# A group-norm and top-k patch kernel on one core: another order of ScalarE's pieces within a tile's step

## The chip, the cores and the metric

The kernel runs on one core of a Trainium2 chip. The metric is the device time of one execution in microseconds; lower is better.

## The reference

The input x has 4 images of 256 channels of 256 x 256 pixels, in float32. It is group-normalised (32 groups of 8 channels, no weights). Each channel's picture is then cut into 8 x 8 patches of 32 x 32 pixels. A score is computed for each patch: half the mean gradient magnitude plus half the mean magnitude. At each of the 64 places the 128 channels with the largest scores keep their normalised patch, the other 128 give zero. The result is x plus that.

```python
s = W_GRAD * _grad_mag(x) + W_ACT * jnp.abs(x)          # x is the normalised one here
sp = s.reshape(n, C, nh, P, nw, P).mean(axis=(3, 5)).reshape(n, C, num_patches)
order = jnp.argsort(-sp, axis=1)
ranks = jnp.argsort(order, axis=1)
mask = (ranks < k).astype(x.dtype)                      # k = 128 of 256 channels
out = x * mask                                          # per patch
...
x = x + _L0_conv_ref(_gn(x))
```

`_grad_mag` is the sum of the absolute central differences across and down, with zeros beyond the picture's edge.

## The kernel before

**Tiles.** The input lies as 64 tiles of 128 partitions x 8192 values (4 MB each): 16 channels x 8 bands of patches are the partitions, the 8 patches of a band lie one after the other in a row. Image 0 is tiles 0 to 15, image 1 tiles 16 to 31, and so on. A ring of four buffers holds the tiles. SP issues the loads (line 457) and stores each tile unchanged to the output (line 461), since half of the patches leave as they came. The kept patches are written again later, in normalised form.

**A step.** The main loop of each engine takes one tile per step. I number the steps by the tile. The engines do different parts and signal each other through semaphores:

- DVE (`step`): statistics of the next tile in four quarters (line 697) and their aggregate (700), eight `larger` operations for the gradient across (719), reductions of what POOL made (`end_columns` 726, `columns_at_edge` 730) and of TensorE's border (735), and the sums of the tile before (756), for which it waits until ScalarE has done that tile's last `v`.
- TensorE: differences down for patches 0 to 4 into three PSUM buffers (lines 537 and 539), the border rows, and the mean over a group (510), which waits for DVE's aggregate and stands ahead of patch 4.
- POOL: differences down for patches 5 to 7 (`difference`, line 320, two buffers), end columns (333), edge columns (343 to 347), and, for a block of four patch places of the image before, the gather of the kept patches (`gather_block`, line 357) and their scatter to the output (`scatter_block`, line 372). Both are indirect DMAs, four per block.
- ScalarE (`sums_of`): absolute sums. It works through a list of pieces, written by hand.

**ScalarE's pieces.** `p0` to `p2` take POOL's differences (line 653); `v0` to `v4` take TensorE's (659); `a0` to `a7` sum |x - mean| of a patch (666); `o0` to `o3` scale and shift the four gathered patches of a block (`finish_place`, line 623). `o0` waits for the gather; `o3` signals `finished`, for which the scatter waits. There are three lists: `ORDER_FIRST` for image 0 (no `o`), `ORDER_RANKING` for tiles 16, 32 and 48, during which the image before is ranked, and `ORDER` for the 45 others.

**Which block when.** In step k POOL scatters the block that ScalarE finished in step k-1 and gathers the block that ScalarE finishes in step k+1. There are three sets of slots, so the gather of step k waits until the scatter of step k-1 has landed. POOL's queue in an ordinary step of images 1 to 3, in this order:

```python
                if n >= 2:
                    scatter_block(n - 2)
                wait_loaded(pool, tile)
...
                    if n >= 0:
                        gather_block(n)
                    difference(tile, 0)
                    end_columns(tile)
                    difference(tile, 1)
                    columns_at_edge(tile)
                    difference(tile, 2)
```

Difference 2 of a tile needs the buffer of difference 0, so it waits for `p0`. SP loads tile k+3 once tile k-1 is done with, its `v4` included (lines 453 to 456). In the last step of an image (`last_step`, t == LAST) POOL also computes the spread and the scales of all groups, and DVE then ranks. After the last tile the remaining blocks of image 3 are gathered, finished and scattered in a loop of their own.

Of the kernel before, what the change touches and what calls it, by code (L numbers as in the profile page):

```python
# [67 lines left out]
ROUNDS = KEPT // 8  # L68

ORDER_FIRST = "p0 a0 v0 a1 p1 a2 v1 a3 a4 p2 v2 a5 a6 v3 a7 v4".split()  # L70
ORDER = "o0 a0 o1 v0 o2 a1 o3 p0 a2 v1 a3 p1 a4 v2 a5 a6 v3 p2 a7 v4".split()
ORDER_RANKING = ("p0 v0 a0 p1 a1 p2 a2 p3 a3 p4 a4 p5 a5 v1 p6 a6 p7 a7 p8 v2 p9 o0 p10 o1 v3 o2 o3 v4"
                 .split())

# [39 lines left out]
def groupnorm_patch_topk(nc: bass.Bass, x: bass.AP, out: bass.AP):  # L114

    ctx = ExitStack()
    with ctx:
# [498 lines left out]
        def _(act):  # L616
# [22 lines left out]
            def sums_of(tile, steps, n=None):  # L639

                r = tile % RING
                buffer = ring[r]
                assert steps[-1] == f"v{PE_DOWN - 1}"
                if tile >= RING:
                    act.wait_ge(recorded, tile - RING + 1)
                for one in steps:
                    kind, k = one[0], int(one[1:])
                    if kind == "p":
                        m = placed_until(tile) + k
                        direction, w = placed(tile)[k]  # L650
                        act.wait_ge(place_ready, m + 1)
                        v = place[m % PLACES][:]
                        nc.scalar.activation(v, v, ACT.Abs, accum_out=sums[r][:, direction, w:w + 1])\  # L653
                            .then_inc(place_free, 1)
                    elif kind == "v":
                        m = PE_DOWN * tile + k
                        act.wait_ge(vertical_ready, m + 1)
                        v = vertical[m % 3][:, 0:INSIDE]
                        nc.scalar.activation(v, v, ACT.Abs, accum_out=sums[r][:, DOWN, k:k + 1])\  # L659
                            .then_inc(vertical_free, 1)  # L660
                    elif kind == "a":
                        if k == 0:
                            act.wait_ge(minus_mean_ready, tile + 1)
                        if tile or k:
                            act.wait_ge(centred, COLS * tile + k)
                        nc.scalar.activation(thrown[:], patch(buffer, k), ACT.Abs, bias=record[r][:, 2:3],  # L666
                                             accum_out=sums[r][:, CENTRED, k:k + 1]).then_inc(centred, 1)
                    elif n is not None:
                        finish_place(n, k)

            act.wait_ge(constants, CONSTANTS)
            for tile in range(ALL_TILES):
# [5 lines left out]
                else:  # L678
                    sums_of(tile, ORDER if image else ORDER_FIRST, n)
            for n in range(STREAMED - 1, ALL_BLOCKS):  # L680
# [261 lines left out]
```

## Time and profile before

| | |
|---|---|
| median of 2 runs | 2191.16 us (2188.93 to 2193.39) |
| profiled execution | 2193.39 us, span 2192.2 us |
| busy, share of the span: DVE / ScalarE / TensorE / POOL | 84% / 66% / 64% / 60% |
| DMA | 777.02 MB, mean 354 GB/s |
| ScalarE pieces `p` / `v` / `a` / `o` | 216 / 320 / 512 / 256 instructions |
| indirect DMAs, gathers / scatters | 256 / 256 |

The profile is of one execution. Times are microseconds from the start of its span, unless marked ns. A busy share is a mean over stages that have different limits. An idle time is given with what ended it, where the semaphores tell.

### The profile page before, as it was taken

To read this page: it belongs to the slowest core of one execution; us is meant where nothing else is said; L and a number is where in the kernel's file an instruction comes from. 1 tells how busy PE (TensorE), PEld (TensorE's weight loads), DVE (VectorE), ACT (ScalarE), POOL (GpSimd) and SP (SyncE) were. 2 spreads that over 40 slices of the span, in tenths; PEclk is the share of its full clock that TensorE was granted. 3 is DMA by queue.
4 is the path that set the end of the run, shared out by engine and by line. 5 is a ranking of instruction groups with operands and counts; after the bars stand their busy time and mean duration, and the time that the engine had idled before them with its cause. 6 is when DMAs were issued, how large, how long until landed. Compare 5 with 4: busy or idle time off the path is not lost.

```text
span 2192.2 us, 15457 instructions
## 1 busy us (share of the span) xinstructions
PE 1401.2 (64%) x3503; PEld 698.8 (32%) x3503; DVE 1849.2 (84%) x3133; ACT 1443.8 (66%) x2377; POOL 1316.9 (60%) x1052
## 2 busy tenths in 40 slices
PE   5877777767477766676577768775776868640000
PEld 2443333333233333333233333342333434320000
DVE  8999999979599899989779989989999999976000
ACT  4666666669387776778396777769767677741343
POOL 4533333357386666678376676777756667544476
PEclk9898888878788878897788879887888978875555
DMA  9999999659899999988989999946979997318887
GB/s 403 393 403 400 401 405 422 236 243 387 368 398 421 420 420 419 375 343 339 418 352 424 422 405 418 413 182 254 422 304 383 419 419 302 143 73 325 339 304 260
DMA packets 94556, 777.02 MB, mean 354 GB/s; under 512 B 17656, under 2 KB 17656, under 8 KB 76032
## 3 DMA queue, kind: packets, MB, share of 16 engines
q1 hardware_dynamic: 20736, 536.88, 59.0%
q0 software_dynamic: 73728, 239.17, 28.7%
q8 instruction: 27, 0.44, 0.1%
q14 instruction: 65, 0.53, 0.1%
HBM read 427.82 MB, written 402.65 MB: 379 GB/s over the span
## 4 chain that ended last, share of the span: by engine, by line
DVE 52%; issue 15%; POOL 14%; DMA 12%; PE 2%; ACT 2%; DVEq 2%; POOLq 1%; SPq 0%
DVE larger L719 20%; DVE stats L697 16%; DMA out_dram<-slots,rows 7%; POOL slots L357 4%; POOL out_dram L372 4%; DVE end_sums L743 3%; POOL place L320 3%; DVE sums L746 2%; DMA slots<-in_x_dram,rows 2%; DVEq L687 2%; DMA ring<-in_x_dram 2%; DVE scratch L834 1%; DVE largest L832 1%; DVE scratch L835 1%; DMA out_dram<-ring 1%
## 5 line engine op out<-in xcount | busy, mean ns | idle before, releaser
L537 PE MATMUL vertical<-ring,plus 128*128 128x512 f32 (+1 forms) x1280 | 711.3, 640 | 88.3 <-ACT vertical L659 87.5
L719 DVE SCALAR_TENSOR_TENSOR larger<-ring 128x960 bf16<-128x960 f32 x488 | 718.6, 1509 | 20.2
L539 PE MATMUL vertical<-ring,minus 128*128 128x512 f32 (+1 forms) x1280 | 679.1, 615 | 0.0
L697 DVE BATCH_NORM_STATS2 stats<-ring 128x6 f32<-128x512 f32 x1024 | 625.0, 678 | 15.5 <-DMA ring<-in_x_dram 12.0
L320 POOL TENSOR_TENSOR place<-ring 128x960 f32<-128x960 f32 x192 | 440.0, 2293 | 257.1 <-ACT place L653 227.6
L666 ACT ACTIVATE thrown<-ring,record 128x1024 bf16<-128x1024 f32 x512 | 581.9, 1136 | 3.3 <-DVE record L708 0.8
L659 ACT ACTIVATE vertical<-vertical 128x960 f32<-128x960 f32 x320 | 304.2, 951 | 365.4 <-PE vertical L539 364.8
L623 ACT ACTIVATE slots<-slots,offset,factor 128x1024 f32<-128x1024 f32 x256 | 309.6, 1229 | 327.5 <-DMA slots<-in_x_dram,rows 169.2
L357 POOL DMA_INDIRECT slots<-in_x_dram,rows x256 | 274.6, 1073 | 209.3 <-DMA out_dram<-slots,rows 100.7
L537 PEld LDWEIGHTS vertical<-ring,plus 128*128 128x128 f32 x1280 | 266.4, 216 | 353.7 <-issue 258.2
L539 PEld LDWEIGHTS vertical<-ring,minus 128*128 128x128 f32 x1280 | 268.6, 210 | 319.8 <-issue 319.8
L372 POOL DMA_INDIRECT out_dram<-slots,rows x256 | 281.7, 1100 | 111.5 <-issue 74.5
L510 PE MATMUL rank_bank<-record,averager 128*128 128x1 f32 x128 | 35.0, 342 | 419.5 <-DVE record L700 413.2
L333 POOL TENSOR_TENSOR ends<-ring 128x512 f32<-128x512 f32 x61 | 95.1, 1558 | 242.8 <-DVE sums L730 242.8
L653 ACT ACTIVATE place<-place 128x960 f32<-128x960 f32 x216 | 213.6, 989 | 25.9 <-POOL place L320 25.9
L510 PEld LDWEIGHTS rank_bank<-record,averager 128*128 128x128 f32 x128 | 30.9, 295 | 463.9 <-DVE record L700 437.3
L743 DVE SCALAR_TENSOR_TENSOR end_sums<-means,end_sums 128x8 f32<-128x8 f32 x61 | 103.2, 1691 | 6.0 <-issue 0.4
L666 ACT ACTIVATION_READ_ACCUMULATOR thrown<-ring,record 128x1 f32 x512 | 96.1, 188 | 0.0
L343 POOL TENSOR_TENSOR edges<-ring 128x448 f32<-128x448 f32 x64 | 90.2, 1409 | 0.0
L520 PE MATMUL border_bank<-ring,plus 128*128 128x512 f32 x128 | 65.4, 592 | 0.0
L746 DVE SCALAR_TENSOR_TENSOR sums<-maxima,end_sums 128x8 f32<-128x8 f32 x61 | 57.5, 943 | 4.5
L659 ACT ACTIVATION_READ_ACCUMULATOR vertical<-vertical 128x1 f32 x320 | 59.4, 186 | 0.0
(102 smaller groups left out, 969.4 us busy)
## 6 DMA issues: line engine op xcount, KB each, us to landing
ring<-in_x_dram SPq DMA_DIRECT2D x63, 4096.0 KB, 16.5
out_dram<-ring SPq DMA_DIRECT2D x51, 4096.0 KB, 27.9
out_dram<-ring SPq DMA_DIRECT2D x14, 2048.0 KB, 12.5
out_dram<-in_x_dram SPq DMA_DIRECT2D x12, 2048.0 KB, 56.7
ring<-in_x_dram SPq DMA_DIRECT2D x4, 1024.0 KB, 7.8
slots<-in_x_dram,rows POOLq DMA_INDIRECT x256
out_dram<-slots,rows POOLq DMA_INDIRECT x256
```

The lines of the kernel that those rows point to most:

```text
L320: made = nc.gpsimd.tensor_tensor(out_place[:], v[:, 2 * PATCH:], v[:, 0:INSIDE], ALU.subtract)
L357: nc.gpsimd.indirect_dma_start(slot(n, j), None, x_rows, bass.IndirectOffsetOnAxis(ap=row, axis=0), bounds_check=ROWS - 1, oob_is_err=Fals ...
L372: nc.gpsimd.indirect_dma_start(out_rows, bass.IndirectOffsetOnAxis(ap=row, axis=0), slot(n, j), None, bounds_check=ROWS - 1, oob_is_err=Fa ...
L537: nc.tensor.matmul(v[:, first:end], plus[:], xs[:, first + 2 * PATCH:end + 2 * PATCH], start=True, stop=False)
L539: done = nc.tensor.matmul(v[:, first:end], minus[:], xs[:, first:end], start=False, stop=True)
L623: done = nc.scalar.activation(slot(n, j), slot(n, j), ACT.Identity, scale=factor[:, q:q + 1], bias=offset[:, q:q + 1])
L653: nc.scalar.activation(v, v, ACT.Abs, accum_out=sums[r][:, direction, w:w + 1])\
L659: nc.scalar.activation(v, v, ACT.Abs, accum_out=sums[r][:, DOWN, k:k + 1])\
L666: nc.scalar.activation(thrown[:], patch(buffer, k), ACT.Abs, bias=record[r][:, 2:3], accum_out=sums[r][:, CENTRED, k:k + 1]).then_inc(cent ...
L697: nc.vector.bn_stats(stats[:, k, :], buffer[:, k * BN:(k + 1) * BN])
L719: nc.vector.scalar_tensor_tensor(out=larger[w % 2][:].rearrange("p (r c) -> p r c", r=PATCH), in0=xs[:, w, :, 2:], scalar=0.0, in1=xs[:, w ...
L743: nc.vector.scalar_tensor_tensor(out=end_sums[:], in0=means[r][:], scalar=-2.0 * (BN // 2), in1=end_sums[:], op0=ALU.mult, op1=ALU.add)
```

## The change

The list `ORDER` is written anew. It has the same 20 pieces.

```diff
-ORDER = "o0 a0 o1 v0 o2 a1 o3 p0 a2 v1 a3 p1 a4 v2 a5 a6 v3 p2 a7 v4".split()
+ORDER = "p0 a0 v0 a1 p1 a2 o0 v1 a3 a4 o1 p2 v2 a5 o2 a6 v3 o3 a7 v4".split()
```

Without its `o` pieces the new list is `ORDER_FIRST`. Nothing else of the kernel differs; the order of the other engines' work is as it was.

## Rows read from the trace of the kernel before

**Rows 1.** The page, busy us (share of the span) x instructions.

```profile
PE 1401.2 (64%) x3503; PEld 698.8 (32%) x3503; DVE 1849.2 (84%) x3133; ACT 1443.8 (66%) x2377; POOL 1316.9 (60%) x1052
```

**Rows 2.** By stretch: length, PE, PEld, DVE, ACT, POOL busy (x), clock, DMA share, GB/s.

```profile
501.00:935.00 434.00, 303.38 (x731) 149.73 (x732) 391.15 (x614) 302.76 (x504) 277.73 (x212) 0.83 0.97 400
1006.00:1440.00 434.00, 308.32 (x732) 150.97 (x733) 394.19 (x614) 303.76 (x504) 287.87 (x215) 0.84 0.98 404
1510.00:1922.00 412.00, 302.86 (x732) 150.19 (x733) 401.60 (x614) 303.56 (x504) 274.05 (x214) 0.85 0.85 343
```

**Rows 3.** ACT's timeline (start, duration, instruction, idle before): steps 17, 19, 20, 31, 33, 47, 49, 49, 63.

```profile
501.49 1.23 ACT L623 ACTIVATE slots<-slots,offset,factor 128x1024 f32<-128x1024 f32 x1
...
587.59 1.24 ACT L623 ACTIVATE slots<-slots,offset,factor 128x1024 f32<-128x1024 f32 x1 [30.80 <-issue]
...
609.16 1.23 ACT L623 ACTIVATE slots<-slots,offset,factor 128x1024 f32<-128x1024 f32 x1
...
935.92 1.23 ACT L623 ACTIVATE slots<-slots,offset,factor 128x1024 f32<-128x1024 f32 x1
...
1006.74 1.23 ACT L623 ACTIVATE slots<-slots,offset,factor 128x1024 f32<-128x1024 f32 x1
...
1440.43 1.23 ACT L623 ACTIVATE slots<-slots,offset,factor 128x1024 f32<-128x1024 f32 x1
...
1510.96 1.23 ACT L623 ACTIVATE slots<-slots,offset,factor 128x1024 f32<-128x1024 f32 x1
...
1517.52 0.95 ACT L659 ACTIVATE vertical<-vertical 128x960 f32<-128x960 f32 x1 [3.06 <-PE vertical L539]
...
1922.51 1.23 ACT L623 ACTIVATE slots<-slots,offset,factor 128x1024 f32<-128x1024 f32 x1
```

**Rows 4.** POOL's timeline, steps 60 and 61: scatters, gathers, differences.

```profile
1818.08 1.77 POOL L372 DMA_INDIRECT out_dram<-slots,rows  x1 [0.15 <-issue]
...
1830.13 2.27 POOL L320 TENSOR_TENSOR place<-ring 128x960 f32<-128x960 f32 x1
...
1842.73 3.00 POOL L320 TENSOR_TENSOR place<-ring 128x960 f32<-128x960 f32 x1 [4.96 <-ACT place L653]
1845.89 1.03 POOL L372 DMA_INDIRECT out_dram<-slots,rows  x1 [0.16 <-issue]
...
1856.12 2.23 POOL L320 TENSOR_TENSOR place<-ring 128x960 f32<-128x960 f32 x1
```

**Rows 5.** ACT's timeline in step 27: a `p`, an `a`, a `v`, an `a`.

```profile
823.60 0.99 ACT L653 ACTIVATE place<-place 128x960 f32<-128x960 f32 x1
...
824.58 1.13 ACT L666 ACTIVATE thrown<-ring,record 128x1024 bf16<-128x1024 f32 x1
...
825.71 0.95 ACT L659 ACTIVATE vertical<-vertical 128x960 f32<-128x960 f32 x1
...
826.69 1.14 ACT L666 ACTIVATE thrown<-ring,record 128x1024 bf16<-128x1024 f32 x1
```

**Rows 6.** Timelines of ACT and POOL behind the last tile: four `o`, then a scatter.

```profile
1944.08 4.62 ACT L623 ACTIVATE slots<-slots,offset,factor 128x1024 f32<-128x1024 f32 x4
...
1949.49 0.96 POOL L372 DMA_INDIRECT out_dram<-slots,rows  x1 [4.34 <-ACT slots L623]
```

**Rows 7.** DVE's timeline in step 61.

```profile
1855.79 7.48 DVE L743 SCALAR_TENSOR_TENSOR end_sums<-means,end_sums 128x8 f32<-128x8 f32 x1
```

**Rows 8.** POOL's timeline in step 19: the first gather.

```profile
568.10 1.13 POOL L357 DMA_INDIRECT slots<-in_x_dram,rows  x1 [21.21 <-DMA out_dram<-slots,rows]
```

**Rows 9.** Timelines of POOL and DVE in step 31: the spread, the copy of the scores.

```profile
934.28 0.23 POOL L381 TENSOR_TENSOR spread<-records 128x16 f32<-128x16 f32 x1 [4.01 <-DVE records L751]
...
963.67 0.40 DVE L808 COPY scratch<-rank_bank 64x240 f32<-64x240 f32 x1 [4.52 <-PE rank_bank L549]
```

**Rows 10.** Waits of the whole span: total us, times, longest.

```profile
ACT slots L623 <- DMA slots<-in_x_dram,rows: 169.2, 16, 35.9
...
POOL slots L357 <- DMA out_dram<-slots,rows: 100.7, 12, 21.2
```

## The prediction

> **What bounds the kernel now.** I began with the page's table of busy times: no engine is full, the vector engine (DVE) is nearest with 84% [rows 1]. The table by stretches, cut at the steps in which the changed list is used, tells more. In images 1 and 2 the DMA engines are busy 0.97 and 0.98 of the time at 400 and 404 GB/s; in image 3, some of whose tiles were copied earlier, DMA falls to 0.85 and DVE fills 401.6 of 412 us [rows 2]. So before the change the transfers set the pace in two images and DVE in the third, and ScalarE (ACT, about 303 us of 434) and GpSimd (POOL, about 280) seem to have room. The change moves work on one of these two, so the question is not how busy they are but what waits for whom around them.
>
> The time stamps of the first `o` of a step (ScalarE, line 623) give the pace. Step 17 starts at 501.5, step 31 at 935.9: 434.4 us for 14 steps, 31.0 each. Steps 33 to 47 take 1440.4 - 1006.7 = 433.7, again 31.0 each; steps 49 to 63 take 1922.5 - 1511.0 = 411.5, 29.4 each [rows 3]. In images 1 and 2 part of this is one large wait near the start. In image 1 steps 17 to 19 take 609.2 - 501.5 = 107.7, and the 11 after them 326.7, 29.7 each.
>
> **What the change does.** No instruction is added or removed. ScalarE works on the same 20 pieces per tile, in another order. The four `o` pieces (the scale and shift of gathered patches) stood at places 1, 3, 5 and 7; now they are at 7, 11, 15 and 18. `p0`, at place 8 before, is now first. It applies to 45 steps: 15 per image in images 1 to 3.
>
> Two things hang on these places. First, POOL opens step k+1 with the scatter of the block that ScalarE finished in step k: it waits for `finished`, so for `o3` of step k. Behind that wait in POOL's queue stand four scatters, the wait for the tile, four gathers, and only then difference 0 of tile k+1. Second, `p0` of step k+1 needs that difference. Before, the ring had room: `o3` ended about 8 us into a step, and `p0` was behind it. POOL's difference 2 (line 320), which waits for `p0`, is what it does right ahead of the scatters [rows 4]. Now `o3` is late, `p0` is first, and between the two lies all of POOL's block: a closed ring through every step.
>
> **The length of the ring.** ScalarE from the start of `p0` to the end of `o3`. Start to start, a `p` takes 824.58 - 823.60 = 0.98 us, an `a` 825.71 - 824.58 = 1.13, a `v` 826.69 - 825.71 = 0.98 [rows 5]. Four `o` in a row take 4.62, so 1.13 each and 1.23 for the last [rows 6]. The new list has ahead of `o3` three `p`, four `v`, seven `a` and three `o`: 3 x 0.98 + 4 x 0.98 + 7 x 1.13 + 3 x 1.13 + 1.23 = 19.4 us.
>
> From the end of `o3` to the first scatter, where the scatter really waits for it: the four `o` end at 1944.08 + 4.62 = 1948.70 and the scatter starts at 1949.49: 0.8 us [rows 6].
>
> From the first scatter to the end of difference 0: in step 61, 1856.12 + 2.23 - 1845.89 = 12.5; in step 60, 1830.13 + 2.27 - 1818.08 = 14.3 [rows 4]. Those are near the shortest and the longest of the steps in which no gather waits for a landing. I take the middle, 13.4.
>
> With 0.1 for the signal back to ScalarE (an estimate: the wait of the opposite sense, `p0` to difference 2, shows no more than that) the ring is 19.4 + 0.8 + 13.4 + 0.1 = 33.7 us. That is above 31.0, above 29.7 and above 29.4, so the ring becomes the bound, and neither the transfers nor DVE.
>
> **What could be late besides.** ScalarE's rest of a step, `a7` and `v4`, is 2.1 us and lies beside POOL's block. `v4` needs TensorE, whose mean waits for DVE's statistics; DVE ends them soon after POOL's `ends`, the instruction right behind difference 0, so `v4` is ready long before place 20. DVE waits for `v4` of tile k in its own step k+1 (line 755), until 19.4 + 2.1 = 21.5 us into ScalarE's step k. Then it has four `larger` and a quarter of the statistics to do before it waits for POOL's next `ends`, over 12 us later. That is well under half of its 391.15 / 14 = 27.9 us per step [rows 2], so it keeps slack. SP issues the load of tile k+4 when `v4` of tile k is done. That is one step of the ring later each time, and its transfer has two steps to land. The DMA work of a step, 31.0 x 0.97 = 30 us, fits in 33.7. These are all covered, and what they would cost uncovered is below.
>
> One contention must be weighed. At 1855.79 DVE's instruction on 8 elements (line 743) takes 7.48 us, while POOL runs its element-wise operations back to back from 1856.12 [rows 7]. In the new order such a stall falls where DVE waits for POOL anyway, so I cost it at nothing. Uncovered, DVE's 27.9 us per step would grow to at most 35.4, which is 1.7 over the ring. The Trainium skill, "SBUF — State Buffer", section "Who interferes with whom", says that DVE and GpSimd share a port pair as an exclusive lock, and the one that comes second is blocked fully. The trace agrees (7.48 us for 8 elements); by that rule alone, with every stall on the path, a step would be 35.4 and not 33.7.
>
> **The sum.** Image 1. Its start has a wait of its own: in step 19 the gather waits 21.2 us until the scatter of step 18 has landed and goes at 568.10, and `o0` waits until 587.59 for the gather of step 18 [rows 3, 8]. DMA is full there, so I leave both moments in place at best. Then step 19's `o3` ends at 587.6 + 13.1 (19.4 less the 6.3 of the six pieces ahead of `o0`) = 600.7, and `p0` of step 20 comes 14.3 later at 615.0, against 609.2: +6. At worst the scatter of step 18, which is issued some 9 us later than before, also lands later: about +14. I take +10. The 11 steps after that: 11 x 33.7 - 326.7 = +44. Together +54.
>
> Image 2 has the same start and the same 14 steps (433.7 against 434.4): +55.
>
> Image 3 has no such wait. Step 49 started at 1511.0 with `o0`, and its `v0` waited until 1517.5 for TensorE [rows 3]. With `v0` third the step counts as begun at 1517.5 - 2.1 = 1515.4, +4.4; then 14 x 33.7 = 471.8 against 411.5, +60.3. Together +65.
>
> The steps in which the ranking starts (31, 47, 63): before, POOL's spread started at 934.28 after 4.0 us of waiting for DVE, and DVE copied the scores at 963.67, 29.4 later, which is 27.8 after the step's first piece. Now DVE is ahead, the spread starts together with `p0`, and it is 29.3 after the first piece: +1.5 each, +4.5 [rows 3, 9]. Image 0, the ranked steps and the tail behind the last ranking use other lists and keep their length.
>
> Sum: 54 + 55 + 65 + 4.5 = 178. The profiled execution took 2193.4 (span 2192.2), so 2371.7; the median of the runs is 2.2 below it: 2370 us, 8.1% more than before.
>
> **The rivals.**
> - The ring, but with waits for landings on it. Twelve gathers waited 100.7 us in all for scatters to land [rows 10]. POOL had room for much of that; on the ring nothing covers it. About 40 us lie in the two starts that I have counted, so 60 more: 2430. For it: scatters took over 35 us to land when DMA was full. Against it: at 33.7 per step DMA is busy only 0.89, so backlogs shrink. The Trainium skill, "DMA: Bandwidth & Descriptors", section "Queues, rings and completion order", says that each DMA engine takes turns between queues packet by packet, so large loads ahead can hold a scatter; that favours this rival, and no row here shows the order of the packets. Chance 0.13.
> - No measurable change: the ring does not close, as POOL's block is shorter than I think. With 19.4 + 0.9 fixed it has to be 10.7 or less to keep 31.0; the shortest seen is 12.5. Time 2191. Chance 0.05.
> - Faster: gathers get more time. ScalarE waited 169.2 us for gathered blocks [rows 10] (about 70 of it in the tail), and now does 6.3 us of other work before it needs one. It decides if POOL's wait for `o3` costs nothing, which needs the same short block. Then images 1 and 2 can drop to what DMA needs, 0.03 and 0.02 of 434, 22 us, and image 3 to DVE's 401.6, 10 us: 2191 - 32 = 2159. Chance 0.04, and only half of that is over 2%.
> - Forecast as summed: 0.78.
>
> **Range.** Lower end: block 12.5 in all 36 steps, -0.9 x 36 = -32, starts at +6 and no cost at the rankings, -12: about 2325. Upper end: landings on the ring, 2430 (block 14.3, or DVE's stalls uncovered in half the steps, ends at about 2400 within it). A measurement of this kernel tells about 2% from no change. Slower by over 2%: 0.91; within: 0.07; faster: 0.02.
>
> **What the profile would show.** Ring right: steps of 33 to 35 us in images 1 to 3, nearly equal; ScalarE idle about 12 us right before `p0`, released by POOL's difference; POOL's first scatter released by ScalarE's `slots`, with some 10 us of idle; DMA share near 0.9; DVE's idle time put down to POOL's `ends` (line 333). The sum is wrong if steps stay at 31 (ring not closed), if gathers wait long for landings (rival one), or if DVE has no idle time (its stalls on the path).

## The result and the profile after

The changed kernel takes 2411.02 us (median of 2 runs, 2410.64 to 2411.4) against 2191.16: a ratio of 1.1004, with a 95% interval of 1.0955 to 1.1052. Ratios here and below come from the runs of a kernel's faster state alone, so they are not exactly quotients of the medians. The time lies in the forecast range, 41 us above the forecast of 2370. The profiled execution took 2417.5 us, its span is 2416.4, 224 more than the span before.

The page after, first busy us (share of the span) x instructions, then the chain that ended last, by engine:

```profile
PE 1427.4 (59%) x3503; PEld 692.3 (29%) x3503; DVE 1695.0 (70%) x3133; ACT 1446.0 (60%) x2377; POOL 1279.3 (53%) x1052
...
ACT 32%; DVE 21%; POOL 19%; issue 19%; DMA 4%; PE 3%; POOLq 1%; DVEq 1%; another core or an unknown queue 0%; SPq 0%; ACTq 0%
```

The work is the same, and DVE even needs 154 us less than in [rows 1]. So all of the loss is waiting. The waits of the whole span after (total, times, longest):

```profile
POOL out_dram L372 <- ACT slots L623: 601.5, 50, 22.1
ACT place L653 <- POOL place L320: 590.1, 57, 38.3
...
DVE end_sums L726 <- POOL ends L333: 225.7, 36, 8.5
...
POOL newton L383 <- issue: 55.7, 3, 39.7
```

The first two are the ring, seen from both sides: POOL's scatter waits for ScalarE's last `o`, and ScalarE's `p0` waits for POOL's difference. Both were small before: 36.4 us in 4 waits and 25.9 us in 4. The last line is one that I did not expect.

By stretches of equal steps, as in [rows 2] (length, PE, PEld, DVE, ACT, POOL busy, clock, DMA share, GB/s):

```profile
504.00:988.00 484.00, 313.97 (x738) 147.72 (x738) 343.76 (x618) 303.37 (x504) 262.31 (x210) 0.84 0.89 359
1102.00:1579.00 477.00, 309.97 (x733) 146.61 (x731) 343.41 (x610) 303.42 (x504) 265.60 (x211) 0.84 0.90 363
1666.00:2142.00 476.00, 310.06 (x733) 146.28 (x731) 341.22 (x606) 303.41 (x504) 264.59 (x211) 0.84 0.74 292
```

DMA fell from 0.97 and 0.98 to 0.89 and 0.90, and DVE from 401.6 to 341.2 us in image 3. No resource sets the pace any more. The three images, so unlike before, now take nearly the same time.

One turn of the ring, in step 25 and 26. ScalarE's timeline (start, duration, instruction, idle before and what ended it): `p0` of step 25, `o3` of step 25, `p0` of step 26.

```profile
785.41 1.00 ACT L653 ACTIVATE place<-place 128x960 f32<-128x960 f32 x1 [12.02 <-POOL place L320]
...
803.76 1.23 ACT L623 ACTIVATE slots<-slots,offset,factor 128x1024 f32<-128x1024 f32 x1
...
819.11 1.00 ACT L653 ACTIVATE place<-place 128x960 f32<-128x960 f32 x1 [12.01 <-POOL place L320]
```

POOL's timeline in between: the first scatter, the second of the four gathers, difference 0 of tile 26.

```profile
805.82 1.02 POOL L372 DMA_INDIRECT out_dram<-slots,rows  x1 [13.00 <-ACT slots L623]
...
812.35 1.83 POOL L357 DMA_INDIRECT slots<-in_x_dram,rows  x1 [0.31 <-issue]
...
816.81 2.21 POOL L320 TENSOR_TENSOR place<-ring 128x960 f32<-128x960 f32 x1
```

From `p0` to the end of `o3`: 803.76 + 1.23 - 785.41 = 19.6 us. To the scatter: 805.82 - 804.99 = 0.8. To the end of difference 0: 816.81 + 2.21 - 805.82 = 13.2. To `p0`: 0.1. Together 33.7 us, the forecast value, and 29 of the 42 steps in the three stretches take just that (33.7, to a tenth).

Where the 224 us are, by the start of the first piece of steps 17, 31, 33, 47, 49 and 63 (before: [rows 3]; after: 503.65, 988.40, 1102.30, 1579.66, 1666.39 and 2142.37):

| stretch | before | after | difference |
|---|---|---|---|
| up to step 17 | 501.5 | 503.7 | +2.2 |
| steps 17 to 31 | 434.4 | 484.7 | +50.3 |
| 31 to 33, with a ranking | 70.8 | 113.9 | +43.1 |
| 33 to 47 | 433.7 | 477.4 | +43.7 |
| 47 to 49, with a ranking | 70.5 | 86.7 | +16.2 |
| 49 to 63 | 411.5 | 476.0 | +64.5 |
| 63 to the end | 269.7 | 274.0 | +4.3 |

The ring accounts for 158.5. The rankings' stretches were to cost little, and cost 59.

**What happened in step 31.** POOL's timeline after, step 31 (the same place as in [rows 9]): difference 0, then the spread, in three instructions with a drain between them.

```profile
986.10 2.21 POOL L320 TENSOR_TENSOR place<-ring 128x960 f32<-128x960 f32 x1
988.26 0.23 POOL L381 TENSOR_TENSOR spread<-records 128x16 f32<-128x16 f32 x1
1028.23 0.22 POOL L383 TENSOR_TENSOR newton<-spread 128x16 f32<-128x16 f32 x1 [39.74 <-issue]
```

The spread starts as difference 0 ends, 0.1 us from `p0` (988.40), as I had said. Then POOL stands for 39.7 us in a `drain` of the program (line 382), and with it TensorE's variance, DVE and the ranking. Before, the same place cost 2.1 us, and 2.8 in the images after; in step 47 it is 12.6 us now and in step 63 3.3. The excess is 37.6 + 9.8 + 0.5 = 48 us.

What is under way meanwhile is told by the queues. First the profile after, from 988 to 1020 us (queue: packets, MB, share of 16 engines):

```profile
DMA packets 834, 13.52 MB, mean 423 GB/s; under 512 B 116, under 2 KB 116, under 8 KB 465
## 3 DMA queue, kind: packets, MB, share of 16 engines
q1 hardware_dynamic: 417, 12.09, 87.6%
q0 software_dynamic: 417, 1.43, 11.0%
```

Then the profile before, from 928 to 937 us, around its own spread (GB/s in 40 equal slices of 0.225 us; queue as above):

```profile
GB/s 328 291 310 291 346 291 291 273 310 364 401 346 346 310 219 200 55 18 36 0 0 0 0 0 0 0 0 0 0 36 0 0 0 0 0 0 0 0 0 0
...
q0 software_dynamic: 339, 1.13, 34.5%
```

Queue 0 holds POOL's gathers and scatters, queue 1 SP's loads and stores. Before, queue 0 was alone and ran dry by 932.4, before POOL reached its spread at 934.3. Now SP's load and three stores, released by the last `v` of step 30, went out while the scatters and gathers of step 31 did, and the two queues share. They do so packet for packet, 417 each, but a packet of SP's holds 29 KB and one of POOL's 3.4 KB: POOL's gathers get a tenth of the bandwidth. "DMA: Bandwidth & Descriptors" of the Trainium skill, section "Queues, rings and completion order", says that an engine takes turns between queues by packet; these equal counts agree, and so do the four quarters of the window (101 packets of queue 0 and 98 of queue 1, 109 and 112, 111 and 110, 96 and 97).

Step 47 shows what the sharing costs. The two queues during the drain, first in step 31 (988.5 to 1028.2 us), then in step 47 (1579.75 to 1592.3 us):

```profile
q1 hardware_dynamic: 448, 12.58, 73.4%
q0 software_dynamic: 931, 3.19, 19.7%
...
q0 software_dynamic: 943, 3.19, 62.4%
q1 hardware_dynamic: 34, 0.59, 14.2%
```

POOL's queue has the same 3.19 MB left in both. With 12.58 MB of SP's beside them the drain takes 39.7 us, with 0.59 MB it takes 12.6.

The end of the drain in step 31, after, from 1018 to 1038 us (GB/s in slices of 0.5 us):

```profile
GB/s 582 352 508 500 303 451 434 115 311 426 426 401 410 426 434 303 123 8 0 0 0 0 0 0 0 0 0 0 0 0 0 0 0 0 0 0 0 0 0 0
```

The last packet ends by 1027, the drain lasts until 1028.1. So the hypothesis is: a drain on POOL waits until its own indirect DMAs have been carried out. That it is POOL's own, and not whatever the DMA engines are doing, the profile before shows at the first drain of the scales in image 1, when queue 0 has been dry for 14 us and queue 1 is at work (38 packets from 942.9 to 946.3, 16 more from 946.3 to 948):

```profile
942.47 3.86 POOL L390 TENSOR_TENSOR rstd<-var,minus_half 128x16 f32<-128x16 f32 x1
946.48 0.21 POOL L392 TENSOR_TENSOR newton<-rstd 128x16 f32<-128x16 f32 x1
```

The drain between the two takes 0.1 us. The experiments had to show the ring and the drain apart.

### The profile page after: what moved, and what is told of

The parts are those of the page before. It is cut to its first block, busy times and chain, and to the rows that moved or that the text cites. A ratio compares the mean times of both kernels' runs of the same rounds, so it can differ in the third digit from the quotient of the medians.

```text
span 2416.4 us, 15502 instructions
## 1 busy us (share of the span) xinstructions
PE 1427.4 (59%) x3503; PEld 692.3 (29%) x3503; DVE 1695.0 (70%) x3133; ACT 1446.0 (60%) x2377; POOL 1279.3 (53%) x1052
## 4 chain that ended last, share of the span: by engine, by line
ACT 32%; DVE 21%; POOL 19%; issue 19%; DMA 4%; PE 3%; POOLq 1%; DVEq 1%; another core or an unknown queue 0%; SPq 0%; ACTq 0%
ACT thrown L666 14%; POOL slots L357 10%; ACT slots L623 9%; DVE larger L719 7%; ACT vertical L659 7%; DVE stats L697 6%; POOL place L320 5%; POOL out_dram L372 4%; ACT place L653 3%; DMA slots<-in_x_dram,rows 2%; DVE scratch L834 1%; DVE sums L746 1%; DVE largest L832 1%; PE vertical L537 1%; DVE scratch L835 1%
## 5 line engine op out<-in xcount | busy, mean ns | idle before, releaser
L537 PE MATMUL vertical<-ring,plus 128*128 128x512 f32 (+1 forms) x1280 | 732.3, 657 | 428.6 <-ACT vertical L659 428.2
L719 DVE SCALAR_TENSOR_TENSOR larger<-ring 128x960 bf16<-128x960 f32 x488 | 651.1, 1371 | 20.3
L372 POOL DMA_INDIRECT out_dram<-slots,rows x256 | 260.5, 1018 | 669.8 <-ACT slots L623 601.5
L537 PEld LDWEIGHTS vertical<-ring,plus 128*128 128x128 f32 x1280 | 258.9, 218 | 730.0 <-ACT vertical L659 421.7
L320 POOL TENSOR_TENSOR place<-ring 128x960 f32<-128x960 f32 x192 | 433.9, 2262 | 39.8 <-ACT place L653 17.3
L357 POOL DMA_INDIRECT slots<-in_x_dram,rows x256 | 290.9, 1136 | 117.1 <-issue 76.3
L726 DVE TENSOR_REDUCE end_sums<-ends 128x8 f32<-128x512 f32 x61 | 41.7, 684 | 225.7 <-POOL ends L333 225.7
L510 PE MATMUL rank_bank<-record,averager 128*128 128x1 f32 x128 | 25.4, 267 | 171.2 <-DVE record L700 171.2
L756 DVE TENSOR_REDUCE records<-sums 128x8 f32<-128x40 f32 x64 | 14.0, 218 | 98.7 <-ACT vertical L659 98.5
```

Source lines behind the costliest of these rows:

```text
L320: made = nc.gpsimd.tensor_tensor(out_place[:], v[:, 2 * PATCH:], v[:, 0:INSIDE], ALU.subtract)
L357: nc.gpsimd.indirect_dma_start(slot(n, j), None, x_rows, bass.IndirectOffsetOnAxis(ap=row, axis=0), bounds_check=ROWS - 1, oob_is_err=Fals ...
L372: nc.gpsimd.indirect_dma_start(out_rows, bass.IndirectOffsetOnAxis(ap=row, axis=0), slot(n, j), None, bounds_check=ROWS - 1, oob_is_err=Fa ...
L537: nc.tensor.matmul(v[:, first:end], plus[:], xs[:, first + 2 * PATCH:end + 2 * PATCH], start=True, stop=False)
L719: nc.vector.scalar_tensor_tensor(out=larger[w % 2][:].rearrange("p (r c) -> p r c", r=PATCH), in0=xs[:, w, :, 2:], scalar=0.0, in1=xs[:, w ...
```

## The experiments

Each list stands for `ORDER`. The kernel before was run beside each batch, with medians of 2199 to 2201 us and runs from 2178 to 2221, some 10 us above the 2191 beside the changed kernel; ratios are to those runs.

### The drains taken away

```diff
-                nc.gpsimd.tensor_tensor(spread2[:], part_mean, nm, ALU.add)
-                pool.drain()
+                nc.gpsimd.tensor_tensor(spread2[:], part_mean, nm, ALU.add)\
+                    .then_inc(pool_done, 1)
+                pool_steps[0] += 1
+                pool.wait_ge(pool_done, pool_steps[0])
```

and likewise for the other six drains of `partition_spread` and `scales`.

> The changed kernel, with the seven drains of POOL in the spread and the scales each replaced by a signal of the same instruction and a wait for it. Theory (the ring sets 33.7 us per step; on top of it, the drain behind the gathers of steps 31, 47 and 63 lasts until POOL's own indirect DMAs have landed): steps stay at 33.7, the waits of 39.7, 12.6 and 3.3 us behind the spread vanish, and the time falls by about 37.6 + 9.8 + 0.6 = 48 us to 2363. Rival (it is not the drain but POOL's or TensorE's other work that is late in these steps): the wait shows up elsewhere and the time stays at 2411.

Measured: 2356.09 us, ratio 1.0685 (1.0586 to 1.0785). The spread's second instruction, from POOL's timeline:

```profile
981.04 0.24 POOL L384 TENSOR_TENSOR spread<-records 128x16 f32<-128x16 f32 x1
981.36 0.22 POOL L388 TENSOR_TENSOR newton<-spread 128x16 f32<-128x16 f32 x1
```

It follows after 0.1 us. The stretches with rankings are 74.8 us each (113.9 and 86.7 with the drains), the 14-step stretches 479.2, 475.7 and 478.0, with steps of 33.7 as before. The time fell by 55 us against 48 expected. As the kernel before was slower in this batch, the true fall is probably larger: the two ratios differ by 3.2%, some 70 us, and the spans of the two profiled executions by 62 us, of which 51 lie in the two stretches with rankings. Ring and drain are two separate costs, and the ring alone is close to what I had forecast in all (2370).

### The spread moved ahead of the scatter, drains kept

```diff
+                if t == LAST:
+                    partition_spread(image)
                 if n >= 2:
                     scatter_block(n - 2)
...
                     difference(tile, 0)
-                    partition_spread(image)
```

> The changed kernel, with POOL's spread put ahead of the scatter in the last step of an image, drains kept. Theory (a drain waits for outstanding indirect DMAs): the drains of the spread find nothing outstanding and last under 1 us, but the first drain inside the scales (behind line 390, after the gathers) takes over the wait and ends at the same moment as before, some 40 us after the gather in step 31. The time falls by about 10 us in all, to 2400. Rival (the drain is long because of where it stands in the code, or because of the spread itself): the wait vanishes and the time falls by 45 us or more.

Measured: 2384.68 us, one run. POOL's timeline in step 31, the instruction behind the spread's first drain, and the one behind the first drain of the scales:

```profile
970.39 0.22 POOL L383 TENSOR_TENSOR newton<-spread 128x16 f32<-128x16 f32 x1 [9.31 <-issue]
...
1023.14 0.22 POOL L392 TENSOR_TENSOR newton<-rstd 128x16 f32<-128x16 f32 x1 [31.81 <-issue]
```

The wait moved to the next drain behind the gathers, which ends 40.5 us after the last of them (issued until 982.6); with the first order it was 42. With the spread in its old place POOL stood idle only 0.1 us at the scales' drain. So it is not the place in the code or the spread, but what is in flight. Two things came out otherwise. The gain was 26 us, not 10 (a ranking's stretch of 100.1 for 113.9, and 73.8 for 86.7, since in step 47 the scales' drain leaves only 5.5 us idle). And the spread's first drain did not vanish: it left 9.3 us idle here and 2.1 in the two images after, although no packet of queue 0 moved from 961 on. The first drain behind indirect DMAs seems to have a price of its own, but no fixed one: at the scales of step 63 it is 0.8 us. The 9.3 us stay unexplained.

### Late `o`, but `p0` fifth

```diff
-ORDER = "p0 a0 v0 a1 p1 a2 o0 v1 a3 a4 o1 p2 v2 a5 o2 a6 v3 o3 a7 v4".split()
+ORDER = "a0 v0 a1 a2 p0 v1 o0 a3 a4 p1 o1 v2 a5 o2 p2 a6 v3 o3 a7 v4".split()
```

> The changed kernel's late places for the o pieces, but p0 moved from first to fifth: a0 v0 a1 a2 p0 v1 o0 a3 a4 p1 o1 v2 a5 o2 p2 a6 v3 o3 a7 v4. Theory (ring from p0 to o3 to POOL's block to p0): the ring is 33.7 - 4.4 = 29.3 us, so steps are 29.3 to 31, as before the change, and the time is 2190 to 2240, with the drains of steps 31 and 47 still long if the gathers are still in flight there. Rival (the late o pieces alone cost, by late scatters): steps stay near 33.7 and the time is over 2350.

Measured: 2277.82 us, ratio 1.0339 (1.0237 to 1.0442), a miss of the range by 38 us, but not the rival's 2350. The steps are what the ring says: the 14-step stretches take 422.1, 429.9 and 415.2 us, less than before the change in images 1 and 2. Most of the loss is at the rankings, 123.3 and 90.1 us, where the drain is as long as in the changed kernel (39.8 and 12.0 us):

```profile
941.36 0.23 POOL L381 TENSOR_TENSOR spread<-records 128x16 f32<-128x16 f32 x1
981.39 0.21 POOL L383 TENSOR_TENSOR newton<-spread 128x16 f32<-128x16 f32 x1 [39.80 <-issue]
```

The stretches are measured from a step's first piece, and here `a0` runs well ahead of `p0`, so that some of the time moves from the stretch before a ranking into the one with it. From step 17 to 33 it is 545.4 us against 505.2 before the change, from 33 to 49 520.0 against 504.2. These 56 us are not all of it: the span is 76 us longer, 15 of them behind the start of step 49. So the ring hangs on `p0` and `o3` together, the long drain on the late `o3` alone.

### The same without the drains

> The late o pieces with p0 fifth (ring 29.3 us), and POOL's drains taken away. Theory (ring and drains are all that the change cost): the stretches from step 31 to 33 and from 47 to 49, which were 123.3 and 90.1 us, go to about 75 each, and the time from 2278 to 2278 - 48 - 15 = 2215, a ratio to the kernel before of about 1.005. Rival (late o pieces cost in a third way): it stays above 2240.

Measured: 2218.52 us, ratio 1.0092 (1.0045 to 1.0138). The rankings' stretches are 84.1 and 83.4 us and not the 75 expected, again with time that moved in from the stretch before: from step 17 to 33 it is 506.4 us against 505.2 before the change, from 33 to 49 507.8 against 504.2. With the ring opened and the drains gone, late `o` pieces cost about 1%, between 0.5 and 1.4. What this rest is was not looked for.

### Early `o`, `p0` first

```diff
+ORDER = "p0 o0 a0 o1 v0 o2 a1 o3 p1 a2 v1 a3 a4 p2 v2 a5 a6 v3 a7 v4".split()
```

> p0 first as in the changed kernel, but the o pieces early as before the change: p0 o0 a0 o1 v0 o2 a1 o3 p1 a2 v1 a3 a4 p2 v2 a5 a6 v3 a7 v4. Theory (ring): o3 ends 9 us after p0 starts, so the ring is about 23 us and does not bind; steps are 29.5 to 31 and the time is within 15 us of 2191. Rival (p0 first alone costs, as ScalarE waits for POOL's difference with all its work behind it): ScalarE idles before p0 in every step and the time is over 2300.

Measured: 2191.51 us, ratio 0.995 (0.9905 to 0.9995). Its stretches:

```profile
502.00:929.00 427.00, 309.14 (x734) 152.50 (x735) 397.78 (x615) 305.43 (x506) 268.47 (x211) 0.84 0.98 405
1003.00:1434.00 431.00, 307.50 (x728) 148.91 (x727) 388.94 (x605) 304.77 (x503) 269.57 (x211) 0.84 0.98 402
```

The transfers are the bound again at 0.98. `p0` in first place is harmless by itself.

### The length of the ring, longer and shorter

Both without drains. One place later for `o3`, and `o2` and `o3` three pieces earlier:

```diff
+ORDER = "p0 a0 v0 a1 p1 a2 o0 v1 a3 a4 o1 p2 v2 a5 o2 a6 v3 a7 o3 v4".split()    # later
+ORDER = "p0 a0 v0 a1 p1 a2 o0 v1 a3 a4 o1 p2 v2 o2 o3 a5 a6 v3 a7 v4".split()    # earlier
```

> The new list without POOL's drains, with o3 one place later (a7 ahead of o3). Theory (the ring's length is the time of a step): each step grows by one piece a, 1.13 us, to 34.8, and the time by 42 x 1.13 = 47 us, to 2403. Rival (steps are held by something else, such as DVE's work or the transfers, and 33.7 only happens to fit): steps stay at 33.7 and the time at 2356.

> The new list without POOL's drains, with o2 and o3 ahead of a5, a6 and v3. Theory: the ring is shorter by two a and a v, 3.3 us, so 30.4; it binds only just, with the transfers' 29.7 to 31 beside it. Steps 30.4 to 31.5 and a time of 2356 - 42 x (2.2 to 3.3) = 2217 to 2264. Rival as before: 2356.

Measured: 2405.1 us and 2246.46 us, one run each. ScalarE's timeline, the start of `p0` in successive steps, first of the later, then of the earlier:

```profile
718.76 1.00 ACT L670 ACTIVATE place<-place 128x960 f32<-128x960 f32 x1 [13.34 <-POOL place L321]
753.78 1.00 ACT L670 ACTIVATE place<-place 128x960 f32<-128x960 f32 x1 [13.35 <-POOL place L321]
```

```profile
705.91 1.00 ACT L670 ACTIVATE place<-place 128x960 f32<-128x960 f32 x1 [9.46 <-POOL place L321]
737.18 1.00 ACT L670 ACTIVATE place<-place 128x960 f32<-128x960 f32 x1 [9.45 <-POOL place L321]
```

Steps of 35.0 and 31.3 us (30.5 or 30.6 in most of image 3), where 34.8 and 30.4 were expected. The time of a step follows `o3`, piece by piece. The 0.2 and most of the 0.9 over are in POOL's block, from the first scatter to the end of difference 0: it takes 13.4 and 14.0 us in these steps, and 13.2 in the changed kernel. Two or three of the eight issues are slow there, and one in the changed kernel.

### Difference 0 ahead of the scatter

```diff
+                early = image and t and t != LAST
+                if early:
+                    wait_loaded(pool, tile)
+                    difference(tile, 0)
                 if n >= 2:
                     scatter_block(n - 2)
```

with the late difference 0 left out in those steps; the changed list, no drains.

> The new list without POOL's drains, and in the ordinary steps of images 1 to 3 POOL does difference 0 ahead of the scatter, not behind the gather. Theory: the ring through p0 is cut. The next one goes through p1, 4.2 us later in ScalarE's list, and has ends and difference 1 (1.5 + 2.2 us) where it had difference 0 (2.2): 33.7 - 4.2 + 1.5 = 31.0 us. Steps of about 31 and a time of 2356 - 42 x 2.7 = 2243. Rival (a late scatter costs by itself, whatever POOL does next): steps stay near 33.7 and the time at 2356.

Measured: 2269.52 us, one run; steps of 30.7 to 31.9 us, apart from a few near the ends of the stretches, for 31.0 expected. ScalarE now waits at `p1`, fifth in the list:

```profile
1366.24 1.00 ACT L676 ACTIVATE place<-place 128x960 f32<-128x960 f32 x1 [11.58 <-POOL place L321]
...
1398.16 1.00 ACT L676 ACTIVATE place<-place 128x960 f32<-128x960 f32 x1 [10.23 <-POOL place L321]
```

That is 31.9 us. The ring through `p0` is cut, and in images 1 and 2 the next one stands in its place, as expected. In image 3 it does not show: ScalarE waits there for TensorE's differences (120.5 us in 16 waits) and 20.9 us in all for POOL's, so that the steps of 31 us have another cause, which was not followed up. The time is 26 us over the expected 2243, and lies in a few long steps. Steps 19 and 37 took 40.9 and 41.9 us, as `o0` waited for its gather (11.0 us in step 37). Steps 30 and 46 took 43.7 and 42.1 us. The edit leaves out the last tile of an image, so `p0` of step 31 still waits for POOL's whole block, after a step in which ScalarE has already waited at `p1`. From the start of that step, 4.2 us of pieces, 9.2 of waiting at `p1` and 15.3 to `o3`, then 0.8 + 13.2, make 42.7 of the 43.7. I should have seen that seam.

### Two candidates to beat both

`p0` first, early `o`, no drains; and the same with difference 0 ahead of the scatter.

> p0 first, the o pieces early (p0 o0 a0 o1 v0 o2 a1 o3 p1 ...), and POOL's drains taken away: a candidate to beat both kernels. The drains there idle 3.3 + 2.8 + 2.8 us behind the spread, of which DVE's ranking waits for part. Theory: the ring is 23 us and never binds, images 1 and 2 stay with the transfers, and up to 9 us are gained: 2180 to 2191, a ratio to the kernel before of 0.990 to 0.998.

> p0 first, o pieces early, no drains on POOL, and difference 0 ahead of the scatter: a second candidate to beat both kernels. Theory: no ring binds, so difference 0 ahead can only shift which of DVE's operations meet POOL's; images 1 and 2 stay with the transfers. Time 2170 to 2195, no difference from the version without it (2181) that can be told.

Measured: 2181.16 us, ratio 0.9947 (0.9909 to 0.9986), and 2190.93 us, ratio 0.9967 (0.9925 to 1.0009). The first is ahead of the kernel before by half a per cent, no more than the kernel with the drains left in (0.995). Removing drains that find nothing or little in flight buys nothing that I can measure.

## Why the prediction was right, and where it was not

- **The pace before, and which work is full.** Right: where the ring is open, images 1 and 2 go back to a DMA share of 0.98.
- **The ring, its path and its length.** Right, and shown. The path: both ends of it can be cut (`p0` later, difference 0 earlier), and early `o` open it too. The length: 19.4 + 0.8 + 13.4 + 0.1 = 33.7 was forecast, and 19.6 + 0.8 + 13.2 + 0.1 measured.
- **DVE's stalls cost nothing.** Right for this order: DVE waits 225.7 us for POOL's `ends`, and its busy time fell. The row behind this step was read too far, though: the 7.48 us instruction of [rows 7] began 0.33 us before POOL's first element-wise operation and ended with POOL's fourth in a row (1863.27 and 1861.91 + 1.33 = 1863.24). It was held as long as POOL worked; that it came second, the row does not show.
- **The starts of images 1 and 2, +10 each.** Image 1 as a whole cost +50.3 for +54. Image 2 cost +43.7, or some 48 with the later first piece of step 33, as the forecast counts from the old one, for +55: I assumed a large wait for a landing there as in image 1, and its first steps took 34.0 and 35.8 us, with none. Image 3 cost +64.5, or 69 counted likewise, for +65. Together 167 for 174.
- **The steps in which the ranking starts, +1.5 each.** This term was wrong. I carried over the 29.4 us from the start of the spread to the scores' copy as if they were work. Among them were two drains whose length depends on what POOL has in flight, and the change moved POOL's DMAs next to SP's burst. From the spread to the copy it is 1053.58 - 988.26 = 65.3 us now. The excess of the drains is 48 us over three rankings, and without them the time is 2356. The rankings' stretches and the tail cost 43.1 + 16.2 + 4.3 = 63.6, so 16 without that. Of these, 9 are the later first pieces of steps 33 and 49, counted with the images, and 7 stand for my 4.5.
- **The rival of waits for landings** was right about the cause, packets taking turns with larger ones, and wrong about the place. It expected them at gathers in the ring. From 500 to 2140 us there was one such wait, of 7.0 us at `o0` of step 19, and none at a gather, with a DMA share of 0.9. They came at a `drain`. That the time lies in the range is in part luck: the sum was 178 for a measured 224, and the room above it, up to 2430, had been left for landings in the ring, not for drains.
- **No change, or faster:** fell. Both needed a ring under 31 us.

## What to carry to other kernels

When work is moved in one engine's list, follow the loop through all engines: what its completion releases, what stands in line behind that, and what the list itself waits for next. Two engines at 60% each can set the pace if each waits for the other once in a step, and the loop's length can be added up from single durations in the trace. And look for instructions whose length depends on what else is in flight: a drain is 0.1 us or 40, so a stretch that holds one can't be moved at its old length.

## What the runs showed of the hardware that was not expected

- A drain on POOL lasts until POOL's own indirect DMAs have been carried out. It leaves 0.1 us idle in image 0, where there are none, and 0.1 us with only SP's transfers under way; 2.1 to 2.8 us in the kernel before, where the last of POOL's had ended some 2 us earlier; 12.6 and 39.7 us with 3.19 MB of POOL's left. In the run with the spread moved, with POOL's last ended 2 to 9 us before, it left 0.8, 2.1, 2.1 and once 9.3 us, which stays unexplained. A signal and a wait on it, between the same two instructions, takes 0.1 us.
- With both queues at work the DMA engines served 417 packets of each, 12.09 MB from one and 1.43 MB from the other in 32 us. The queue with the 3.4 KB packets got 11% of the engines' time.
- An issue of an indirect DMA takes 1.0 us, or up to 1.9 when it meets certain work of DVE: the one at 812.35 above took 1.83, with DVE's `larger` (line 719) started at 812.15. From 500 to 2150 us in the changed kernel all 47 issues of over 1.15 us overlap a `larger`; 85 others overlap one too and are not slow. "SBUF — State Buffer" of the Trainium skill, section "Who interferes with whom", has DVE operations with two SBUF inputs in conflict with POOL's reads. A `larger` has two, but whether it is a read that the issue waits for was not tried.
